# Second attention's inversion and pace, the value store's queue, and int16 rounding in the quantised stage

## What was changed

The second attention inverts at the 20th look in place of the 10th, and spreads its looks over 0.93 in place of 0.96 of the columns. The stores of the first attention's values go from SyncE's queue to ScalarE's. In the quantised stage the rounded gate and up are written by ScalarE as int16 into memory that is free by then, which is one instruction in place of two; a sigmoid on one column runs ahead of the first gate copy; and ScalarE raises five of the six gate products by the constant, VectorE one, in place of three and three.

```diff
@@ -213,10 +214,7 @@
                 sp.wait_ge(proj_out, U_KC + KPIECES * (c + 1))
                 for s in range(3):
                     sp.dma_start(S.kc[s, 2 * c:2 * c + 2].rearrange("g r n -> (g r) n"), kc[:, s, :]).then_inc(kc_stored, 16)
-            for c in range(KCH):
-                n = rows_of(c, CTX)
-                sp.wait_ge(proj_out, U_V + 2 * (c + 1))
-                sp.dma_start(S.v[c, 0:n, :], vs[0:n, c % 2, :]).then_inc(v_stored[c % 2], 16)
+            sp.wait_ge(proj_out, U_V + 2 * KCH)
             for to, of in context_rows(wv, I["L0_xattn_Wv_ipa"], twice=False):
                 sp.dma_start(to, of).then_inc(ipa_in, 16)
             for c, u in early_vc + late_vc:
@@ -315,6 +313,10 @@
                 for nb in range(KPIECES):
                     at, w = key_piece(nb, CTX)
                     first_part(U_KC + KPIECES * c + nb, kc[:, 0, at:at + w], w, bkc[:, c:c + 1])
+            for c in range(KCH):
+                n = rows_of(c, CTX)
+                act.wait_ge(proj_out, U_V + 2 * (c + 1))
+                act.dma_start(S.v[c, 0:n, :], vs[0:n, c % 2, :]).then_inc(v_stored[c % 2], 16)
             for u in range(XT_UNITS):
                 act.wait_ge(x_turned, u + 1)
                 nc.scalar.copy(xnT[:, :, 2 * P * u:2 * P * (u + 1)],
@@ -719,7 +721,7 @@
     S_BANKS, O_BANK, L_BANKS = 0, 6, (4, 5, 7)
 
     TAIL_AT = {8: "spread"} if own_sum else {}
-    JOIN_AT, INVERT_AT = 3, 20 if own_sum else 10
+    JOIN_AT, INVERT_AT = 3, 20
     APPLY_AFTER = 4
     ADDERS = 2
     PACED = 2
@@ -750,7 +752,7 @@
 
 
     last_turn = NS - 1 if rounds == 1 else NS
-    PACE = 0.96
+    PACE = 0.96 if own_sum else 0.93
     slots, at = [], 0
     for st in range(AHEAD, last_turn):
         for k, columns in enumerate((stacks * BLK, stacks * BLK, 4 * BLK * (st % rounds == rounds - 1))):
@@ -1707,13 +1709,16 @@
         xT = sb("xT", [P, DCH, TOK])
         gate, up = sb("gate", [P, NF, TOK]), sb("up", [P, NF, TOK])
         sig = sb("sig", [P, 2, TOK])
+        gate16 = mem.xn[:].rearrange("p t d -> p (t d)").bitcast(I16).rearrange("p (f n) -> p f n", n=TOK)
+        up16 = xT[:].rearrange("p i n -> p (i n)").bitcast(I16).rearrange("p (f n) -> p f n", n=TOK)
+        table = sb("table", [P, 1])
         maxes = sb("maxes", [P, 5, NF])
         one, every = sb("one", [P, 5]), sb("every", [P, 5])
         step, inv, k_in = sb("step", [P, 5]), sb("inv", [P, 5]), sb("k_in", [P, 5])
         magic = sb("magic", [P, 2])
         res = sb("res", [P, 2, 2 * D])
 
-        RAISED, ROUNDED = 3, 4
+        RAISED, ROUNDED, RING = 1, 4, 4
         X, G, U, GG, O = range(5)
 
         own_s, max_ready, max_spread = s("own"), s("max_ready"), s("max_spread")
@@ -1725,6 +1730,9 @@
         o_ready_dve, o_ready_act = s("o_ready_dve"), s("o_ready_act")
         out_ready, res_ready = s("out_ready"), s("res_ready")
         stored = [s("stored0"), s("stored1")]
+        def up_whole(f):
+            return up16[:, f, :] if f < RING else gate16[:, f - 2, :]
+
         block = ctx.enter_context(nc.Block())
 
         @block.gpsimd
@@ -1796,33 +1804,43 @@
                 act.wait_ge(raised, raises.n)
                 nc.scalar.activation(a, a, ACT.Identity, bias=magic[:, 1:2]).then_inc(ready, 1)
 
-            def rounded(a, factor, ready):
-
-                raise_by_magic(a, factor)
-                lower(a, ready)
-
+            act.wait_ge(magic_set, 2)
+            raises.inc(nc.scalar.activation(table[:], magic[:, 1:2], ACT.Sigmoid))
             for v in range(NF):
                 copy(v)
-            act.wait_ge(magic_set, 2)
             for f in range(NF):
 
                 if f == 0:
                     act.wait_ge(scaled, 2)
                 if f == NF - 1:
                     copy(NF + f)
-                rounded(gate[:, f, :], inv[:, G:G + 1], rg_ready)
+                if f >= RING:
+                    act.wait_ge(sig_used, f - RING + 1)
+                nc.scalar.activation(gate16[:, f % RING, :], gate[:, f, :], ACT.Identity, scale=inv[:, G:G + 1]).then_inc(rg_ready, 1)
                 act.wait_ge(rg_ready, f + 1)
                 if f >= 2:
                     act.wait_ge(sig_used, f - 1)
-                nc.scalar.activation(sig[:, f % 2, :], gate[:, f, :], ACT.Sigmoid, scale=step[:, G:G + 1]).then_inc(sig_ready, 1)
+                nc.scalar.activation(sig[:, f % 2, :], gate16[:, f % RING, :], ACT.Sigmoid, scale=step[:, G:G + 1]).then_inc(sig_ready, 1)
                 if f < NF - 1:
                     copy(NF + f)
+            def whole_up(f):
+                nc.scalar.activation(up_whole(f), up[:, f, :], ACT.Identity, scale=inv[:, U:U + 1]).then_inc(up_ready, 1)
+
+            def raised_product(f):
+                nc.scalar.activation(gate[:, f, :], gate[:, f, :], ACT.Identity, scale=k_in[:, GG:GG + 1], bias=magic[:, 0:1]).then_inc(gg_raised, 1)
+
             act.wait_ge(scaled, 3)
-            for f in range(NF):
-                rounded(up[:, f, :], inv[:, U:U + 1], up_ready)
+            for f in range(RING):
+                whole_up(f)
+            act.wait_ge(sig_used, RING)
             act.wait_ge(scaled, 4)
-            for f in range(RAISED, NF):
-                nc.scalar.activation(gate[:, f, :], gate[:, f, :], ACT.Identity, scale=k_in[:, GG:GG + 1], bias=magic[:, 0:1]).then_inc(gg_raised, 1)
+            raised_product(1)
+            raised_product(2)
+            whole_up(4)
+            raised_product(3)
+            whole_up(5)
+            raised_product(4)
+            raised_product(5)
 
             act.wait_ge(scaled, 5)
             for q in range(BLOCKS):
@@ -1887,9 +1905,9 @@
                     scale_of(U, maxes[:, U, :])
 
                 dve.wait_ge(sig_ready, f + 1)
-                sg, gt = sig[:, f % 2, :], gate[:, f, :]
+                sg, g16, gt = sig[:, f % 2, :], gate16[:, f % RING, :], gate[:, f, :]
                 done(nc.vector.tensor_scalar(sg, sg, 65535.0 / 65536.0, MAGIC / 65536.0, ALU.min, ALU.add))
-                nc.vector.scalar_tensor_tensor(gt, sg, MAGIC / 65536.0, gt, ALU.subtract, ALU.mult).then_inc(sig_used, 1)
+                nc.vector.scalar_tensor_tensor(gt, sg, MAGIC / 65536.0, g16, ALU.subtract, ALU.mult).then_inc(sig_used, 1)
                 if f < NF - 1:
                     dve.wait_ge(f_copied, NF + f + 1)
                     largest(U, f, up)
@@ -1905,7 +1923,7 @@
                 else:
                     dve.wait_ge(gg_raised, f - RAISED + 1)
                 dve.wait_ge(up_ready, f + 1)
-                done(nc.vector.scalar_tensor_tensor(ut, gt, MAGIC, ut, ALU.subtract, ALU.mult))
+                done(nc.vector.scalar_tensor_tensor(ut, gt, MAGIC, up_whole(f), ALU.subtract, ALU.mult))
                 largest(O, f, up)
             dve.wait_ge(own_s, own.n)
             done(nc.vector.tensor_scalar(k_in[:, U:U + 1], step[:, U:U + 1], step[:, GG:GG + 1], None, ALU.mult))
```

More of the change, by code:

```diff
@@ L20 @@
 BF16 = mybir.dt.bfloat16
+I16 = mybir.dt.int16
 ALU = mybir.AluOpType
```

## What the kernel has to compute

```python
def _L1_ffn_ref(x, w_gate, w_up, w_down):
    def act_qdq(x):                       # 16 bits, one scale for the whole tensor
        qmax = 2.0 ** 15 - 1.0
        scale = jnp.maximum(jnp.max(jnp.abs(x)) / qmax, 1e-12)
        return jnp.clip(jnp.round(x / scale), -qmax - 1.0, qmax) * scale
    ...
    x = act_qdq(x)
    up = act_qdq(x @ lpbq_dequant(w_up).T)
    gate = act_qdq(x @ lpbq_dequant(w_gate).T)
    sig = fixed_qdq_u16(jax.nn.sigmoid(gate))
    gate = act_qdq(gate * sig)
    o = act_qdq(gate * up)
    return o @ lpbq_dequant(w_down).T

x = x + _L0_xattn_ref(_layernorm(x), ctx_768, ...)
x = x + _L0_ffn_ref(_layernorm(x), ...)
x = x + _L1_xattn_ref(_layernorm(x), ctx_768, ...)   # softmax(q k^T / 4) v, 16 heads of 16
x = x + _L1_ffn_ref(_layernorm(x), ...)
```

## The kernel as it stood

| what | value |
|---|---|
| time, median of 3 | 2380.38 us (2376.82 to 2381.43) |
| profiled execution's own time | 2379.4 us |
| its span | 2377.6 us |
| PE busy | 2182.5 us (92%) |
| DVE busy | 1715.9 us (72%) |
| ACT busy | 1147.3 us (48%) |
| VectorE's idle time before the last value copy (129.23 us), released by the store DMA values<-vs | 1.52 us |
| TensorE's last value matmuls (x4 from 127.77 us) | 1.08 us |
| the chain's stretch in the quantised stage up to the last product | 2181.49 to 2330.30 us |

### Its profile

How to read it: one execution, slowest core, us unless ns; L and a number is a source line. 1 busy time by engine, 2 the same in 40 slices (tenths; PEclk the granted TensorE clock), 3 DMA queues, 4 the chain that set the end, 5 groups by cost and what they waited for, 6 DMA issues and landing times. The chain is left out here.

```text
span 2377.6 us, 50938 instructions
## 1 busy us (share of the span) xinstructions
PE 2182.5 (92%) x18996; PEld 1131.2 (48%) x18996; DVE 1715.9 (72%) x3178; ACT 1147.3 (48%) x1321; POOL 655.9 (28%) x355
## 2 busy tenths in 40 slices
PE   7898999999999999999989993999999999999927
PEld 4354444444444444455566661444444444346416
DVE  5634777777777777777725775898988989544494
ACT  1112355555555555555521220577777777822591
POOL 0001255555555555555521212000000000050000
PEclk9999899999999999999989995899999999999968
DMA  6421401111111111110010005500211200010001
GB/s 204 181 94 38 101 10 42 40 42 40 42 40 42 40 42 40 42 40 11 10 50 0 14 14 96 75 12 15 51 25 35 45 11 7 12 45 0 0 0 36
DMA packets 102748, 100.03 MB, mean 42 GB/s; under 512 B 45788, under 2 KB 79042, under 8 KB 102564
## 3 DMA queue, kind: packets, MB, share of 16 engines
q1 hardware_dynamic: 90182, 84.60, 13.9%
q10 hardware_dynamic: 12382, 12.65, 2.4%
HBM read 60.01 MB, written 24.62 MB: 36 GB/s over the span
## 5 line engine op out<-in xcount | busy, mean ns | idle before, releaser
L1083 DVE TENSOR_REDUCE a_peaks<-ps 128x1 f32<-128x400 f32 (+1 forms) x2048 | 1053.2, 567 | 244.9 <-PE ps L963 227.6
L1150 ACT ACTIVATE a_probs<-ps 128x1024 f32<-128x1024 f32 x800 | 797.1, 1022 | 542.5 <-PE ps L1002 485.3
L1002 PE MATMUL ps<-a_qst,a_kst 97*32 97x512 bf16 (+2 forms) x6336 | 762.7, 382 | 9.5 <-ACT a_probs L1150 3.1
L963 PE MATMUL ps<-a_kst,a_qst 96*32 96x401 bf16 (+1 forms) x6144 | 721.6, 346 | 39.7 <-POOL a_outs L880 17.6
L1015 PE MATMUL ps<-a_probs,a_vst 128*64 128x512 f32 (+2 forms) x3328 | 666.5, 592 | 0.6 <-ACT a_probs L1150 0.6
L963 PEld LDWEIGHTS ps<-a_kst,a_qst 96*32 96x32 bf16 (+1 forms) x6144 | 264.9, 100 | 438.0 <-DVE a_peaks L1083 247.1
L1002 PEld LDWEIGHTS ps<-a_qst,a_kst 97*32 97x32 bf16 (+2 forms) x6336 | 306.3, 103 | 260.9 <-issue 79.9
L822 POOL TENSOR_TENSOR a_sums<-a_sums,a_probs 128x1024 f32<-128x1024 f32 x128 | 315.5, 2465 | 240.8 <-ACT a_probs L1150 240.8
L1015 PEld LDWEIGHTS ps<-a_probs,a_vst 128*64 128x64 f32 (+2 forms) x3328 | 193.0, 123 | 85.1 <-issue 37.2
L865 POOL TENSOR_TENSOR attn<-a_outs,a_recip 128x512 f32 (+1 forms) x16 | 20.5, 1279 | 613.5 <-DMA a_recip<-rows 613.5
L822 DVE TENSOR_TENSOR a_sums<-a_sums,a_probs 128x1024 f32<-128x1024 f32 x128 | 159.6, 1247 | 31.7 <-ACT a_probs L1150 31.7
(11 more groups left out here) (256 smaller groups left out, 1857.2 us busy)
## 6 DMA issues: line engine op xcount, KB each, us to landing
a_qst<-qs_attn SPq DMA_DIRECT2D x44, 256.0 KB
a_recip<-rows SPq DMA_DIRECT2D x64, 128.0 KB, 2.9
a_vst<-values SPq DMA_DIRECT2D x40, 192.0 KB
a_kst<-keys SPq DMA_DIRECT2D x36, 200.0 KB
keys<-ks SPq DMA_DIRECT2D x8, 800.0 KB, 3.4
values<-vs SPq DMA_DIRECT2D x12, 512.0 KB, 2.7
a_qst<-queries SPq DMA_DIRECT2D x18, 256.0 KB
a_recip<-rows SPq DMA_DIRECT2D x64, 64.0 KB, 2.1
```

The costliest lines, as they stand in the source:

```text
L963: ins = nc.tensor.matmul(ps[m0:m0 + narrow, bank, 0:PIECE], qst[0:p1_rows, par, j, 0, query:query + narrow], kst[0:p1_rows, par, j, 0, at: ...
L1002: ins = nc.tensor.matmul(ps[m0:m1, S_BANKS + 2 * (st % 2) + q, :], kst[0:rows, par, j, stack, c * P + m0:c * P + m1], qst[0:rows, par, j, ...
L1083: nc.vector.tensor_reduce(peaks[:, j * TPB + t, quarter:quarter + 1], ps[:, bank, 0:PIECE], AX.X, ALU.max).then_inc(look_reduced, 1)
L1150: nc.scalar.activation(probs[0:k, st % ring], ps[0:k, S_BANKS + 2 * (st % 2):S_BANKS + 2 * (st % 2) + 2, :], ACT.Exp, scale=scale).then_in ...
```

## On the chip

Change in run time: +0.33%.

The changed kernel took 2385.62 us (median of 16 runs, 2382.41 to 2390.29) against 2378.3 us of the kernel before in the same comparison: a ratio of 1.0033, 95% interval 1.0026 to 1.0041, so 7 to 8 us slower where 11.6 us faster was forecast. The profiled execution has a span of 2387.3 us.

The account below looks back on a forecast made before the run. The prediction took TensorE to bound the second attention and a ScalarE-VectorE chain the quantised stage. Its terms, -5.5 + 1 - 7.1 = -11.6 us, gave 2368.8 us, range 2361.5 to 2375.5 us.

Parts of the forecast that it names:

- the quantised stage: Quantised stage: 3.3 us gained around the first sigmoid and 3.8 us in the last product, together 7.1 us less.
- the closer pace: Second attention: looks spread over 0.93 leave 0.53 us each, about what VectorE needs; priced at plus 1 us.
- Its other terms: Inversion in the second attention 5.5 us less, quantised stage 7.1 us less, stores' queue nothing.
- the inversion: Second attention: at look 20 the row sums have landed, so five waits of about 1.1 us go, 5.5 us less.
- What sets the pace in the second attention: Second attention: TensorE sets the pace, busy for 36.2 of 37.0 us, VectorE for 33.4.
- The store's queue: First attention's value stores: priced at nothing; TensorE's matmuls for the last copy end only 0.4 us before VectorE's 1.52 us wait.
- the 3.3 forecast: Quantised stage, before the first sigmoid: second rounding pass (2.0 us) and table load (1.3 us) go, 3.3 us gained.
- the 3.8 forecast: Quantised stage, last product: two raises of 1.3 us go to ScalarE and a 1.2 us wait goes, 3.8 us gained.
- The other side: Second attention: VectorE becomes the limit, TensorE stalls over 0.85 us more in 15 blocks, 13 us, 2382 us; slower: chance 0.03.

## Looking back

### Why the prediction was wrong

The main cause is the closer pace. With the pace put back to 0.96 and all else as changed, the kernel took 2368.9 us, 16.8 us less than the changed kernel's 2385.6 us, and with the pace of 0.93 alone the kernel before rose from 2379.4 to 2399.1 us. The prediction charged the pace 1 us for all blocks together; that term of its sum is the step that failed. Its other terms promised 12.6 us, and without the new pace 10.5 us came (2368.9 us against 2379.4 us): too much was expected of the inversion, and a little too little of the quantised stage. That the 2368.8 us forecast for the whole is also what the kernel without the new pace took is luck.

**What sets the pace in the second attention.** The prediction said TensorE, since it was busy for 36.2 of 37.0 us and VectorE for 33.4 us. But TensorE's busy share held waits. By an estimate from the starts of its matmuls, they fill 33.9 us of a block at the spacing that they have where nothing waits (0.17 us a look, 0.22 us half a step's scores, 0.86 us a value product), and at a pace of 0.96 with the rest of the change the other 2.7 of 36.6 us are waits. The runs show that VectorE limits the block too: with half the columns of each of its reductions left out, a block at a pace of 0.96 fell from 36.6 to 35.5 us. The Trainium skill, page "VectorE: DVE Perf Modes", the section "Rules for kernel authors", calls `tensor_reduce` the slowest VectorE operation. In this trace it is level with another: 2.29 us for a reduction of 2048 columns, 2.28 us for a product of as many. VectorE needs 0.49 us from one look to the next where looks are ready (two looks in 1.06 us, one of them 0.57 us).

**What the closer pace does.** The prediction divided 0.93 of a block by 64 looks, got 0.53 us, about VectorE's own rate, and took the match for harmless. An average doesn't show what the rounding to steps (a step is the scores of 128 keys for two heads) does to single places. TensorE's waits in a block grew from 2.7 us at 0.96 to 3.9 us in the changed kernel. The growth lies at the first three turns of a block and the looks between them, where the waits went from 1.23 to 2.49 us. A turn is TensorE's spreading of a head's shift, which ScalarE then copies; looks and turns take three banks of PSUM in rotation. Around each turn TensorE waits three times: 0.26 us for VectorE at a look some 3 us ahead of the turn, 0.17 us for VectorE before the turn, and 0.36 us at the third look behind it, which takes the turn's bank, for ScalarE's copy. Three times 0.79 us are 2.4 us of the 2.49. At 0.96, with full reductions, no look waits for such a copy. The last two waits in the changed kernel's trace, TensorE first, then ScalarE:

```profile
1715.64 0.34 PE L965 MATMUL ps<-a_kst,a_qst 96*32 96x401 bf16 x4
1715.98 0.23 PE L974 MATMUL ps<-identb,a_shifts 128*32 128x128 bf16 x1
1716.00 0.63 PE L1017 MATMUL ps<-a_probs,a_vst 128*32 128x512 f32 x3
...
1716.88 0.53 PE L965 MATMUL ps<-a_kst,a_qst 96*32 96x401 bf16 x7
...
1717.93 0.35 PE L965 MATMUL ps<-a_kst,a_qst 96*32 96x401 bf16 x4
```

```profile
1717.30 0.58 ACT L1134 CAST a_qst<-ps 1x512 f32 x1
1718.63 1.94 ACT L1152 ACTIVATE a_probs<-ps 128x1024 f32<-128x1024 f32 x2 [0.75 <-PE ps L1004]
```

The turn starts 0.34 us after the look ahead of it, where 0.17 us would do, and the look at 1717.93 us starts right after ScalarE's copy, which ends at 1717.88 us.

**The end of the block is not it.** At 0.93 the last looks stand earlier, and VectorE's idle time behind them grew from 2.03 to 2.68 us. That looks like half of the loss, but TensorE's waits there did not grow (1.49 us at 0.96, 1.39 us in the changed kernel). With looks 54 to 63 (counted from 0) put back where 0.96 has them, and so VectorE's gap back at 2.03 us, the block still took 37.8 us and the kernel 2385.8 us. The opposite move, the last four looks alone brought forward at a pace of 0.96, did cost 0.60 us a block, but there three looks came to stand in a row and two of them waited 0.31 us each for VectorE, which the changed kernel doesn't have.

**Which place at the turns is left open.** With the second and third turn moved behind the value product, the wait of 0.17 us before each of them went and that of the third look grew from 0.36 to 0.52 us, the same sum; nothing was won (2386.8 us). With the three third looks moved behind the scores of their steps, their waits for the copy fell from 1.02 to 0.37 us a block and the looks' waits for VectorE grew from 1.46 to 2.01 us; 0.1 us a block was won (2383.1 us). With half of each reduction left out, 0.93 still cost 1.3 us a block more than 0.96, and of its 1.61 us of waits at the turns 1.50 were for the copy (0.29 of 0.43 us at 0.96). So the loss doesn't need VectorE's rate, and taking away the wait for the copy alone lets VectorE's take its place. That both moves together would give the loss back was not tried.

**The inversion.** The mechanism was right: at the 20th look nothing waits, and every block takes 36.6 to 36.7 us. The gain was set too high. By itself the move took the kernel from 2379.4 to 2377.2 us, a ratio of 0.9991 (0.998 to 1.0002), where 5.5 us were forecast. In the traces 13 periods together fell by 4.7 us. But at the end of the attention, where no looks are left, the time from the last look to the last value product grew from 29.3 to 30.6 us, and that execution began its looks 0.6 us later, so that 2.8 us remain on the whole. Why the end grew is open.

**The store's queue.** Forecast at nothing. It wasn't run alone. The last value copy waits for its store as long as before (1.54 for 1.52 us), and the kernel with the inversion alone, less the 7.7 us of the quantised stage, would take 2369.5 us, against 2368.9 us with the store moved too: less than the runs scatter.

**The quantised stage.** Forecast at 7.1 us, it gave 7.7 us in the trace (148.7 to 141.0 us); it wasn't run alone either. The wait before VectorE's first use of the sigmoid fell from 7.65 to 4.18 us, 3.5 us for the 3.3 forecast. The stretch in which gate and up are multiplied, from VectorE's first raise to its last maximum, fell from 32.5 to 28.6 us, 3.9 us for the 3.8 forecast. The Trainium skill, page "ScalarE: Activation LUTs", the section "What ACT_TABLE_LOAD costs", measures a load at about 1283 ns; the trace has 1.28 us before and after, and the change only moved it to where ScalarE was idle. The section adds a drain of about 1380 ns behind a load; the trace of the kernel before shows none, as its sigmoid started 1.29 us after the load did, at 2241.62 after 2240.33 us.

**The other side.** The prediction named the way in which the time would end slower: closer looks make VectorE the limit and cost 0.85 us or more in each of 15 blocks, with 2382 us. It gave this a chance of 0.03. The cost was 1.15 us a block, and VectorE was only part of it: 1.02 us of TensorE's waits ended with ScalarE's copies of the turns. The chance was the second error: the pace had been priced from averages, with nothing in the rows that bounded it at 1 us.

### What to carry to other kernels

Where two engines feed each other through a few banks, a busy share doesn't say which of them has room: TensorE showed 35.8 busy of 36.6 us and yet waited for 2.7 us. Compare the spacing of its matmuls with the spacing that they have where nothing waits, and note what ended each wait. A gap of the other engine that grew is not yet a cost: VectorE's at the end of the block grew by 0.65 us without one more wait of TensorE there. A placement that is rounded to steps has to be compared step by step, since a hundredth or three of pace also moves which instruction stands between a turn, its copy and the bank's next user.

### What the runs showed that was not expected

One wait can take the place of another almost wholly: moving the turn gave 0 us and moving the look that takes its bank gave 0.1 us a block, while the period is 1.15 us above that of the other pace. An idle time that is taken away may come back one instruction later: ScalarE's 0.75 us became 0.26 us behind its copy and 1.10 us ahead of the next exponential, where 0.65 us had been in the changed kernel.

VectorE's reductions cost more time than its idle time lets one think: leaving out half of each at a pace of 0.96 made the whole kernel 18 us faster (2368.9 to 2350.7 us, one run), though VectorE had been idle for 3.6 of 36.6 us.
